# A difference and a product moved from GpSimd to VectorE, with new orders of work on four engines and no semaphore increment ahead of GpSimd's DMA instructions

## The chip, the cores and the metric

One NeuronCore of a Trainium2 chip runs the whole kernel. The metric is the time of one execution on the device in microseconds (us); a run's time is the median of its rounds. The engines are named as in the profile: PE (TensorE, the matmuls), PEld (its weight loads), DVE (VectorE), ACT (ScalarE), POOL (GpSimd) and SP (SyncE, which here only starts DMAs; its queue is SPq).

## What is computed

The input x has 32 sequences of 256 tokens with 128 channels in f32, so 8192 tokens. The reference, cut to what matters:

```python
xn = layernorm(x)
s  = rwkv_block(xn)                      # recurrent attention, then channel mixing
g  = silu(mixture_of_experts(xn))
return x + s * g

def rwkv_block(x):
    h  = ln(x) * ln1_w + ln1_b
    hx = shift(h)                        # h of the token before
    xk = h * tmk + hx * (1 - tmk)        # xv, xr the same way
    k, v, sr = xk @ kw, xv @ vw, sigmoid(xr @ rw)
    x = x + (sr * wkv(k, v)) @ ow.T      # wkv: a scan over the 256 tokens
    h = ln(x) * ln2_w + ln2_b ; hx = shift(h)
    kk = square(relu(mix(h, hx, f_tmk) @ f_kw.T))
    return x + sigmoid(mix(h, hx, f_tmr) @ f_rw.T) * (kk @ f_vw.T)

def mixture_of_experts(x):               # 8 experts, top 1, plus a shared one
    e, score = argmax(x @ gate_w.T), sigmoid(max(x @ gate_w.T))
    return swiglu(x, shared) + swiglu(x * score, expert[e])
```

## The kernel before

The tokens are cut into 16 chunks of 512 (two sequences each), and every buffer of a chunk is 128 partitions by 512. Each engine has a program written out by hand: a long list of calls such as `key(4)` or `expert_slot(-2)`, each of which issues the few instructions of one step for one chunk c (or one expert tile n), behind the semaphore waits that it needs. An engine runs its list strictly in order. So a call whose wait isn't met holds up all that stands behind it on that engine.

Three stretches follow each other, and overlap. First every chunk is normalised, transposed and routed: DVE makes the statistics, POOL takes a power for the inverse root (`first`, L1584), ACT writes xn, PE transposes and makes the router's logits, and DVE finds each token's row in a table sorted by expert (s_pos, once in four chunks). POOL then sends the rows of xn to that table in HBM by 64 indirect DMAs (`scatter_rows`, L1613), 16 for each s_pos. Beside it the first chunks go through attention and the shared expert. When all 64 have landed, SP loads tiles of 128 rows back (xs), and in the second stretch 71 expert tiles go through PE, ACT, DVE and POOL: POOL scales the loaded rows by their score (`scale_rows`, L1620), PE transposes and multiplies them (`expert_slot`), and POOL sends the result out by an indirect DMA (`expert_rows_out`, L1625). Between the slots the attention and the channel mixing of chunks 2 to 13 are woven in. The third stretch joins both halves of the answer and stores it (`final_sum`, `final_part`, `final_store`).

For one chunk of the attention the order of steps is: `make_z1` (DVE), `z1_transpose` (PE), `make_h1` (ACT, L954), the difference D1 = h - hx (`make_d1` on POOL, L1590), the three mixes XK, XV, XR (`time_mixes` on DVE, L2057), `key`, `value`, `receptance` (PE), the scans and exponentials (`running_max`, `differences`, `state_b`, `state_a`, `den_and_num` on DVE, `decays` on ACT), the logarithm and inverse of the denominator (`inverse_of_den`, ACT, L977 and L979), `make_tn` (DVE, L2115), the product RW = NUM * LQ (`make_rw` on POOL, L1606), `attention_out` (PE, L398), and `make_x2` (DVE, L2125 to L2135), whose inverse root is POOL's again (`rstd_of_x2`, L1599). All of these buffers but a few exist once, so the next chunk waits until they are read.

`settle(eng)` adds one to a semaphore that nobody waits for. It stands on POOL between the wait and the DMA instruction in `scatter_rows` (64 times), `expert_rows_out` (71 times) and `final_store` (13 times), and on DVE in two other places.

Of the kernel before, what the change touches and what calls it, by code (L numbers as in the profile page):

```python
# [48 lines left out]
def program(nc, x, vecs, cst, att_w, f_kw, f_vw, gate_w, sh_up, sh_dn, ex_w, out):  # L49
# [7 lines left out]
    with ctx:  # L57
# [134 lines left out]
        def vec(n):  # L192
            return VEC[:, n:n + 1]
# [143 lines left out]
        def _(pe):  # L337
            def first_transpose(c):
                pe.wait_ge(s_xn, c + 1)
# [6 lines left out]
            def logits(c):  # L346
                pe.wait_ge(s_xt, c + 1)
# [24 lines left out]
            def key(c):  # L372
                pe.wait_ge(s_mix, 3 * c + 1)
                nc.tensor.matmul(BK[:, :], part(ATT, 0, CH), XK[:, :], start=True, stop=True).then_inc(s_k, 1)
# [16 lines left out]
            def attention_out(c):  # L391
                pe.wait_ge(s_rw, c + 1)
# [20 lines left out]
            def ffn_key(c, q):  # L413
                if q == 0:
# [21 lines left out]
            def shared_down(m):  # L436
                pe.wait_ge(s_hs, 2 * m + 2)
# [19 lines left out]
            def shared_part(m, q):  # L457
                if q == 0:
# [59 lines left out]

            pe.wait_ge(s_w, 16 * 2)
            first_transpose(0)  # L520
            z1_transpose(0)
            pe.wait_ge(s_wu, 16)
            shared_part(0, 0)
            first_transpose(1)
            pe.wait_ge(s_wc, 16 * 2)
            logits(0)
            shared_part(0, 1)
            pe.wait_ge(s_wd, 16)
            shared_part(1, 0)
            first_transpose(2)  # L530
            logits(1)
            pe.wait_ge(s_wa, 16)
            key(0)
            first_transpose(3)
            logits(2)
            logits(3)
            receptance(0)
            first_transpose(4)
            shared_part(1, 1)
            logits(4)  # L540
            first_transpose(5)
            shared_part(2, 0)
            logits(5)
            first_transpose(6)
            routing_prefix(0)
            value(0)
            logits(6)
            shared_part(2, 1)
            first_transpose(7)
            logits(7)  # L550
            shared_part(3, 0)
            first_transpose(8)
            z1_transpose(1)
            shared_part(3, 1)
            first_transpose(9)
            logits(8)
            shared_part(4, 0)
            first_transpose(10)
            logits(9)
            first_transpose(11)  # L560
            key(1)
            routing_prefix(1)
            first_transpose(12)
            shared_part(4, 1)
            logits(10)
            first_transpose(13)
            logits(11)
            logits(12)
            value(1)
            shared_part(5, 0)  # L570
            first_transpose(14)
            receptance(1)
            logits(13)
            shared_part(5, 1)
            routing_prefix(2)
            first_transpose(15)
            z1_transpose(2)
            shared_part(6, 0)
            key(2)
            pe.wait_ge(s_half, 1)  # L580
            attention_out(0)
            shared_part(6, 1)
            logits(14)
            receptance(2)
            logits(15)
            shared_part(7, 0)
            routing_prefix(3)
            z1_transpose(3)
            shared_part(7, 1)
            shared_part(8, 0)  # L590
            z2_transpose(0)
            value(2)
            shared_part(8, 1)
            shared_part(9, 0)
            shared_part(9, 1)
            key(3)
            ffn_receptance(0)
            value(3)
            pe.wait_ge(s_wf, 16 * 2)
            ffn_key(0, 0)  # L600
            ffn_key(0, 1)
            ffn_value(0, 0)
            ffn_key(0, 2)
            z1_transpose(4)
            ffn_key(0, 3)
            ffn_value(0, 1)
            attention_out(1)
            shared_part(10, 0)
            ffn_value(0, 2)
            receptance(3)  # L610
            shared_part(10, 1)
            z2_transpose(1)
            shared_down(10)
            ffn_value(0, 3)
# [4 lines left out]
            key(4)  # L619
            ffn_key(1, 3)  # L620
            ffn_value(1, 0)
            ffn_value(1, 1)
            ffn_value(1, 2)
            attention_out(2)
            ffn_value(1, 3)
            z1_transpose(5)
            expert_slot(-2)
            receptance(4)
            expert_slot(-1)
            value(4)  # L630
            expert_slot(0)
            expert_slot(1)
            expert_slot(2)
            z2_transpose(2)
            expert_slot(3)
            expert_slot(4)
            ffn_receptance(2)
            ffn_key(2, 0)
            key(5)
            ffn_key(2, 1)  # L640
            expert_slot(5)
            ffn_key(2, 2)
            expert_slot(6)
            ffn_key(2, 3)
            expert_slot(7)
            attention_out(3)
            value(5)
            expert_slot(8)
            ffn_value(2, 0)
            ffn_value(2, 1)  # L650
            expert_slot(9)
            ffn_value(2, 2)
            ffn_value(2, 3)
            receptance(5)
            z1_transpose(6)
            z2_transpose(3)
            expert_slot(10)
            expert_slot(11)
# [3 lines left out]
            key(6)  # L662
            ffn_key(3, 2)
            ffn_key(3, 3)
            expert_slot(12)
            value(6)
            receptance(6)
            attention_out(4)
            ffn_value(3, 0)
            expert_slot(13)  # L670
            ffn_value(3, 1)
            ffn_value(3, 2)
            ffn_value(3, 3)
            z1_transpose(7)
            expert_slot(14)
# [2026 lines left out]
```

## Time and profile before

| what | us |
|---|---|
| time, median of 3 runs | 472.0 (471.44 to 476.53) |
| the profiled execution, span from first to last instruction | 482.7 |
| busy in that span: PE | 435.8 (90%) |
| busy: DVE | 405.1 (84%) |
| busy: ACT | 344.8 (71%) |
| busy: POOL | 312.6 (65%) |

The profile is of one execution of its own, which was slower than each of the timed ones: its span alone is 10.7 us over the median and 6.2 us over the slowest of the three. What lies around the span isn't in the trace. Busy time of PE counts pipelined matmuls with modelled ends, so a PE that is busy need not be at its peak.

### The profile page before, as it was taken

What the parts mean: (1) busy time and instruction counts of PE and PEld (TensorE: products, weight loads), DVE (VectorE), ACT (ScalarE), POOL (GpSimd) and SP (SyncE); (2) the same over time, 40 slices, a digit from 0 to 9 for tenths busy, and PEclk for the clock granted to TensorE, in tenths of its full rate; (3) what the DMA queues carried; (4) which work ended last, traced back from release to release, by engine and by line L of the source; (5) the groups of instructions that cost most, each with busy time, mean ns of one, the idle gap of its engine ahead of it and who ended that gap; (6) DMA issues with size and microseconds to landing.
All of it is one profiled execution on the core that took longest, in us unless ns stands there. A gap on an engine that the chain in (4) does not pass through costs nothing. (4 is left out here: it accounts for less than half of the span.)

```text
span 482.7 us, 9423 instructions
## 1 busy us (share of the span) xinstructions
PE 435.8 (90%) x2635; PEld 328.2 (68%) x2635; DVE 405.1 (84%) x905; ACT 344.8 (71%) x669; POOL 312.6 (65%) x300
## 2 busy tenths in 40 slices
PE   2998889966897999989999999998899999789995
PEld 1665666633464778687977878786779695547673
DVE  4798977946996899999998887989987999988474
ACT  4687756624676959877896969785877887965743
POOL 6326887572888668748778677769586976337230
PEclk9998966997999999999999999999999999989998
DMA  8221671110361156335445553546545560689632
GB/s 242 67 79 55 176 295 40 35 45 17 88 202 41 51 141 201 110 115 158 143 145 169 174 152 116 176 134 189 152 142 172 168 175 19 161 175 186 67 37 73
DMA packets 55202, 61.30 MB, mean 127 GB/s; under 512 B 5920, under 2 KB 43297, under 8 KB 55088
## 3 DMA queue, kind: packets, MB, share of 16 engines
q1 hardware_dynamic: 43536, 48.71, 34.5%
q0 software_dynamic: 11184, 11.94, 11.2%
q8 instruction: 21, 0.34, 0.3%
q14 instruction: 29, 0.24, 0.2%
q10 hardware_dynamic: 432, 0.08, 0.1%
HBM read 46.97 MB, written 17.59 MB: 134 GB/s over the span
## 5 line engine op out<-in xcount | busy, mean ns | idle before, releaser
L1625 POOL DMA_INDIRECT routed_out<-xh,xs x71 | 86.2, 1214 | 24.2 <-issue 15.2
L486 PEld LDWEIGHTS bank_ring<-xh,ew 128*128 128x128 f32 x568 | 70.6, 192 | 16.9 <-issue 14.4
L1613 POOL DMA_INDIRECT tokens_by_expert<-xn,pos x64 | 67.7, 1058 | 19.6 <-issue 17.3
L486 PE MATMUL bank_ring<-xh,ew 128*128 128x128 f32 x568 | 75.8, 276 | 3.5 <-DVE hx L2189 3.4
L431 PEld LDWEIGHTS bank_out<-fvw,kk 128*128 128x128 f32 x512 | 62.2, 192 | 10.7 <-issue 10.2
L431 PE MATMUL bank_out<-fvw,kk 128*128 128x128 f32 x512 | 64.6, 275 | 0.6 <-ACT kk L1013 0.6
L1620 POOL TENSOR_SCALAR xs<-xs 128x128 f32<-128x128 f32 x71 | 60.0, 850 | 6.8 <-DMA xs<-tokens_by_expert 5.2
L500 PE MATMUL bank_ring<-ew,hx 128*128 128x128 f32 x284 | 43.3, 275 | 0.0
L1044 ACT ACTIVATE xh<-bank_ring 128x256 f32<-128x256 f32 (+1 forms) x75 | 27.6, 368 | 17.5 <-PE bank_ring L500 11.2
L1013 ACT ACTIVATE kk<-rk 128x512 f32<-128x512 f32 x64 | 39.3, 625 | 0.4
L500 PEld LDWEIGHTS bank_ring<-ew,hx 128*128 128x128 f32 x284 | 37.6, 192 | 1.0 <-issue 0.5
L1599 POOL TENSOR_TENSOR x_sm<-x_sm,minus_half 128x4 f32<-128x4 f32 x16 | 19.6, 1227 | 27.7 <-DVE x_sm L2135 27.5
L986 ACT ACTIVATE z<-x,x_sm 128x128 f32<-128x128 f32 x64 | 26.3, 483 | 11.8 <-DVE x_sm L2140 10.2
L2189 DVE TENSOR_TENSOR hx<-px,bank_ring 128x256 f32<-128x256 f32 x71 | 28.6, 411 | 6.8 <-ACT px L1034 5.8
L421 PE MATMUL bank_fa<-xk,fkw 128*128 128x512 f32 x64 | 33.6, 607 | 0.8 <-DVE xk L2151 0.8
L421 PE MATMUL bank_fb<-xk,fkw 128*128 128x512 f32 x64 | 33.6, 607 | 0.1
L1637 POOL DMA_DIRECT2D out<-xn x13 | 17.1, 1509 | 24.0 <-DVE xn L2207 17.8
L1590 POOL TENSOR_TENSOR d<-h 128x512 f32<-128x512 f32 x16 | 17.7, 1106 | 22.4 <-ACT h L954 22.3
L1034 ACT ACTIVATE px<-bank_ring 128x256 f32<-128x256 f32 x71 | 26.5, 381 | 7.3 <-PE bank_ring L486 6.5
L470 PE MATMUL bank_ring<-xt,sup 128*128 128x512 f32 x44 | 26.9, 699 | 5.2 <-ACT tg L1023 3.1
L925 ACT ACTIVATE xn<-xi,nb,rs 128x128 f32<-128x128 f32 x64 | 26.2, 484 | 5.3 <-DVE nb L1948 5.3
L441 PEld LDWEIGHTS bank_ring<-sdn,hs 128*128 128x128 f32 x176 | 22.1, 200 | 10.1 <-DVE hs L2170 7.2
(181 smaller groups left out, 1080.3 us busy)
## 6 DMA issues: line engine op xcount, KB each, us to landing
ew<-ex_w SPq DMA_DIRECT2D x71, 384.0 KB
xi<-x SPq DMA_DIRECT2D x19, 256.0 KB, 2.9
xs<-tokens_by_expert SPq DMA_DIRECT2D x71, 66.0 KB
ew<-routed_out SPq DMA_DIRECT2D x16, 256.0 KB, 3.3
out<-x SPq DMA_DIRECT2D x2, 1664.0 KB
out<-xn POOLq DMA_DIRECT2D x13, 256.0 KB, 6.2
routed_out<-xh,xs POOLq DMA_INDIRECT x71
tokens_by_expert<-xn,pos POOLq DMA_INDIRECT x64
```

The costliest lines, as they stand in the source:

```text
L421: nc.tensor.matmul((FA, FB)[q % 2][:, :], part(FKW, q, P), XK2[:, :], start=True, stop=True)\
L431: last = nc.tensor.matmul(part(BO, j, CH), KK[:, q * CHUNK + j * P:q * CHUNK + (j + 1) * P], part(FVW, q, CH), start=(q + j == 0), stop=(q ...
L470: nc.tensor.matmul(ring(5 * m + 3 * q + 1)[:, :], part(SUP, EQ + q, P), part(XT, m, CHUNK), start=True, stop=True).then_inc(s_su, 1)
L486: last = nc.tensor.matmul(part(GU[n % 2], q, P), part(w, q, P), xt[:, 0:P], start=True, stop=True)
L500: last = nc.tensor.matmul(BX[:, P:P + CH], part(h, q, P), part(w, 2 * EQ + q, CH), start=(q == 0), stop=(q == EQ - 1))
L1013: nc.scalar.activation(part(KK, q, CHUNK), part(RK, q % 2, CHUNK), ACT.Square).then_inc(s_kk, 1)
L1034: nc.scalar.activation(PX[n % 2][:, :], GU[n % 2][:, 0:EF], ACT.Silu).then_inc(s_px, 1)
L1044: nc.scalar.activation(XH[n % NXH][:, a:b], BX[:, a:b], ACT.Copy).then_inc(s_xh, 1)
L1613: nc.gpsimd.indirect_dma_start(xs_dram, bass.IndirectOffsetOnAxis(ap=POS[:, t:t + 1], axis=0), XN[:, t * XROW:(t + 1) * XROW], None).then_ ...
L1620: nc.gpsimd.tensor_scalar(xs[:, 0:CH], xs[:, 0:CH], xs[:, CH + 1:CH + 2], None, ALU.mult).then_inc(s_xsc, 1)
L1625: nc.gpsimd.indirect_dma_start(routed_dram, bass.IndirectOffsetOnAxis(ap=XS[(n - 2) % NXS][:, CH:CH + 1].bitcast(i32), axis=0), XH[n % NXH ...
L2189: nc.vector.tensor_tensor(HX[n % NHX][:, :], PX[n % 2][:, :], GU[n % 2][:, EF:2 * EF], ALU.mult)\
```

## The change

Two instructions of every chunk move from POOL to DVE: the difference D1 is now issued at the head of `time_mixes`, and `make_rw` is a DVE call. The mixes wait each for their own reader of the chunk before (s_k, s_v, s_r) in place of the last one. `settle` is gone from POOL's three DMA steps; DVE keeps its own. The inverse roots `second_rstd(0)` and `(1)` are both on POOL (of them (1), over three chunks, was a logarithm and an exponential on ACT). Some waits that stood in the lists are now in the functions, at the first call; `state_a` and `state_b` wait for the chunk before's `den_and_num`, and ACT's `shared_out` for the chunk's logits. The lists of PE, ACT, POOL and DVE are in a new order throughout; SP's is the same. The calls are otherwise the same in kind and number, but ACT loads a table 40 times in place of 38.

```diff
             def shared_out(m):
+                act.wait_ge(s_lg, m + 1)
                 act.wait_ge(s_sd, m + 1)
...
-            def make_d1(c):
-                pool.wait_ge(s_h1, c + 1)
-                if c > 0:
-                    pool.wait_ge(s_mix, 3 * c)
-                nc.gpsimd.tensor_tensor(batches(D1[:, :]), now(H1), before(H1), ALU.subtract).then_inc(s_d1, 1)
-
-            def second_rstd_of_first():
-                b = R2_PARTS[1] * TPC
-                pool.wait_ge(s_v2, 3)
-                nc.gpsimd.tensor_tensor(R2[:, 0:b], V2[:, 0:b], NH[:, 0:b], ALU.pow).then_inc(s_r2, 2)
+            def second_rstd(k):
+                a, b = R2_PARTS[k] * TPC, R2_PARTS[k + 1] * TPC
+                pool.wait_ge(s_v2, 3 * k + 3)
+                nc.gpsimd.tensor_tensor(R2[:, a:b], V2[:, a:b], NH[:, 0:b - a], ALU.pow).then_inc(s_r2, 2)
...
-            def make_rw(c):
-                pool.wait_ge(s_tn, c + 1)
-                pool.wait_ge(s_iq, c + 1)
-                if c > 0:
-                    pool.wait_ge(s_att, c)
-                nc.gpsimd.tensor_tensor(RW[:, :], NUM, LQ[:, :], ALU.mult).then_inc(s_rw, 1)
-
             def scatter_rows(t):
+                if t == 0:
+                    pool.wait_ge(s_tok, 1)
                 if t % GT == 0:
                     pool.wait_ge(s_pos, t // GT + 1)
                     pool.wait_ge(s_sc, t // GT + 1)
-                settle(pool)
                 nc.gpsimd.indirect_dma_start(
...
             def expert_rows_out(n):
                 pool.wait_ge(s_xh, n + 3)
-                settle(pool)
                 nc.gpsimd.indirect_dma_start(
...
                     pool.wait_ge(s_fv, p + 1)
-                    settle(pool)
                     nc.gpsimd.dma_start(rows(out, m), xn(m), accum_op=ALU.add).then_inc(s_out[p % 4], 16)
...
-            scatter_rows(41)
-            make_d1(3)
-            scatter_rows(42)
...
             def time_mixes(c):
+                dve.wait_ge(s_h1, c + 1)
+                nc.vector.tensor_tensor(batches(D1[:, :]), now(H1), before(H1), ALU.subtract).then_inc(s_d1, 1)
                 dve.wait_ge(s_d1, c + 1)
-                if c > 0:
-                    dve.wait_ge(s_r, c)
-                for dst, m in ((XK, V_TMK), (XV, V_TMV), (XR, V_TMR)):
+                for dst, m, read in ((XK, V_TMK, s_k), (XV, V_TMV, s_v), (XR, V_TMR, s_r)):
+                    if c > 0:
+                        dve.wait_ge(read, c)
                     nc.vector.scalar_tensor_tensor(batches(dst[:, :]), batches(D1[:, :]), vec(m), before(H1),
                                                    ALU.mult, ALU.add).then_inc(s_mix, 1)
...
             def state_b(c):
                 dve.wait_ge(s_e1, c + 1)
+                if c > 0:
+                    dve.wait_ge(s_num, c)
                 dve.wait_ge(s_e2, c + 1)
...
+            def make_rw(c):
+                dve.wait_ge(s_tn, c + 1)
+                dve.wait_ge(s_iq, c + 1)
+                if c > 0:
+                    dve.wait_ge(s_att, c)
+                nc.vector.tensor_tensor(RW[:, :], NUM, LQ[:, :], ALU.mult).then_inc(s_rw, 1)
```

POOL's program, before, from the 36th scatter to the first scaled tile (tokens_by_expert is the table of the scatter, d the difference, rw the product, x_sm the inverse root of `rstd_of_x2`, xs a loaded tile):

```order
L1613 DMA tokens_by_expert<-xn,pos 67456x132 x7
L1590 TENSOR_TENSOR d<-h 128x512
L1613 DMA tokens_by_expert<-xn,pos 67456x132 x10
L1606 TENSOR_TENSOR rw<-den_num,lq 128x512
L1613 DMA tokens_by_expert<-xn,pos 67456x132 x4
L1599 TENSOR_TENSOR x_sm<-x_sm,minus_half 128x4
L1613 DMA tokens_by_expert<-xn,pos 67456x132 x3
L1606 TENSOR_TENSOR rw<-den_num,lq 128x512
L1613 DMA tokens_by_expert<-xn,pos 67456x132 x4
L1590 TENSOR_TENSOR d<-h 128x512
L1613 DMA tokens_by_expert<-xn,pos 67456x132
L1620 TENSOR_SCALAR xs<-xs 128x128
```

The same place on POOL now, from the 17th scatter on (the code's lines have moved, L1619 is the scatter, L1611 `rstd_of_x2`, L1626 `scale_rows`):

```order
L1619 DMA tokens_by_expert<-xn,pos 67456x132 x21
L1611 TENSOR_TENSOR x_sm<-x_sm,minus_half 128x4
L1619 DMA tokens_by_expert<-xn,pos 67456x132 x18
L1611 TENSOR_TENSOR x_sm<-x_sm,minus_half 128x4
L1619 DMA tokens_by_expert<-xn,pos 67456x132 x9
L1626 TENSOR_SCALAR xs<-xs 128x128 x2
L1611 TENSOR_TENSOR x_sm<-x_sm,minus_half 128x4
```

Of the steps between the scatters only the two inverse roots are left; the second of them stands in front of the last nine scatters.

DVE's program, before, at the mixes of chunk 6 (d of L2148 is the channel mixing's own difference, which was on DVE all along; hx the gated half of an expert tile):

```order
L2148 TENSOR_TENSOR d<-h 128x512
L2151 SCALAR_TENSOR_TENSOR xr<-d,vectors,h 128x512
L2151 SCALAR_TENSOR_TENSOR xk<-d,vectors,h 128x512
L2189 TENSOR_TENSOR hx<-px,bank_ring 128x256
L2099 TENSOR_TENSOR q_and_q_value<-q_and_q_value,bank_v 128x512
L2057 SCALAR_TENSOR_TENSOR xk<-d,vectors,h 128x512
L2057 SCALAR_TENSOR_TENSOR xv<-d,vectors,h 128x512
L2057 SCALAR_TENSOR_TENSOR xr<-d,vectors,h 128x512
L2110 TENSOR_TENSOR den_num<-bb_aa,q_and_q_value 128x1024
```

DVE's program now at the mixes of chunk 6 (L2096 is `make_tn`, L2026 the difference, L2104 the product, L2177 hx):

```order
L2096 SCALAR_TENSOR_TENSOR den_num<-tr,den_num 128x512
L2026 TENSOR_TENSOR d<-h 128x512
L2031 SCALAR_TENSOR_TENSOR xk<-d,vectors,h 128x512
L2031 SCALAR_TENSOR_TENSOR xv<-d,vectors,h 128x512
L2031 SCALAR_TENSOR_TENSOR xr<-d,vectors,h 128x512
L2104 TENSOR_TENSOR rw<-den_num,lq 128x512
L2128 SCALAR_TENSOR_TENSOR x_sm<-x_mv,x_sm 128x4
L2177 TENSOR_TENSOR hx<-px,bank_ring 128x256 x2
```

The difference now stands right ahead of its three mixes, and the product some four instructions behind `make_tn`, so that ACT has that long for the inverse.

## Rows read from the trace of the kernel before

**Rows 1.** Windows: length, busy PE, PEld, DVE, ACT, POOL, granted clock, DMA share, GB/s.

```profile
0.00:20.00 20.00, 10.86 (x36) 6.41 (x37) 11.12 (x53) 12.67 (x25) 10.82 (x22) 1.00 0.58 173
20.00:160.00 140.00, 120.58 (x589) 79.97 (x588) 113.20 (x327) 88.87 (x166) 91.57 (x85) 0.90 0.29 95
160.00:420.00 260.00, 250.24 (x1730) 204.54 (x1730) 238.09 (x447) 206.83 (x414) 190.33 (x178) 1.00 0.50 146
420.00:482.70 62.70, 54.12 (x287) 37.32 (x285) 42.66 (x81) 36.39 (x65) 19.86 (x16) 0.95 0.66 105
```

**Rows 2.** POOL's groups from 40 to 157.2 us: count | busy, mean ns | idle before, releaser.

```profile
L1613 POOL DMA_INDIRECT tokens_by_expert<-xn,pos x64 | 67.7, 1058 | 19.6 <-issue 17.3 <-DVE pos L2017 2.3
...
L1590 POOL TENSOR_TENSOR d<-h 128x512 f32<-128x512 f32 x4 | 4.2, 1046 | 12.8 <-ACT h L954 12.8
L1606 POOL TENSOR_TENSOR rw<-den_num,lq 128x512 f32<-128x512 f32 x3 | 3.9, 1309 | 0.1
```

**Rows 3.** Timeline of POOL around the scatter's end: start, us, instruction, idle before.

```profile
119.75 1.04 POOL L1590 TENSOR_TENSOR d<-h 128x512 f32<-128x512 f32 x1 [9.12 <-ACT h L954]
...
135.38 1.28 POOL L1606 TENSOR_TENSOR rw<-den_num,lq 128x512 f32<-128x512 f32 x1
...
141.66 2.04 POOL L1599 TENSOR_TENSOR x_sm<-x_sm,minus_half 128x4 f32<-128x4 f32 x1
...
155.64 1.48 POOL L1613 DMA_INDIRECT tokens_by_expert<-xn,pos  x1 [0.17 <-issue]
161.22 1.14 POOL L1620 TENSOR_SCALAR xs<-xs 128x128 f32<-128x128 f32 x1 [4.10 <-DMA xs<-tokens_by_expert]
```

**Rows 4.** Timeline of ACT: the inverse of chunk 1's denominator.

```profile
123.28 0.63 ACT L979 ACTIVATE lq<-lq 128x512 f32<-128x512 f32 x1
```

**Rows 5.** POOL's groups from 157 to 420 us: the two moved operations.

```profile
L1606 POOL TENSOR_TENSOR rw<-den_num,lq 128x512 f32<-128x512 f32 x12 | 17.0, 1414 | 10.4 <-DVE den_num L2115 4.4 <-ACT lq L979 3.2 <-PE bank_fb L398 1.8
...
L1590 POOL TENSOR_TENSOR d<-h 128x512 f32<-128x512 f32 x11 | 12.5, 1134 | 8.4 <-ACT h L954 8.3
```

**Rows 6.** DVE by line: ns min/median/max, of like operations and of five others.

```profile
L2148 DVE TENSOR_TENSOR d<-h x16: 667/682/693, 126.5 to 466.7; 128x512 f32<-128x512 f32 x16
...
L2207 DVE TENSOR_TENSOR xn<-xt,xn x16: 680/684/694, 417.5 to 478.5; 128x512 f32<-128x512 f32 x16
...
L2162 DVE SCALAR_TENSOR_TENSOR xn<-xi,x x16: 691/693/2393, 152.9 to 477.7; 128x512 f32<-128x512 f32 x16
...
L2049 DVE TENSOR_TENSOR z<-xn,r x16: 659/688/2303, 9.5 to 379.7; 128x512 f32<-128x512 f32 x16
...
L2151 DVE SCALAR_TENSOR_TENSOR xk<-d,vectors,h x16: 745/748/2126, 127.8 to 468.1; 128x512 f32<-128x512 f32 x16
...
L1948 DVE SCALAR_TENSOR_TENSOR nb<-mv,rs x16: 139/155/1772, 6.7 to 76.1; 128x4 f32<-128x4 f32 x16
...
L2079 DVE TENSOR_SCALAR dd<-dd,vectors x16: 485/488/1858, 34.6 to 409.9; 128x512 f32<-128x512 f32 x16
```

**Rows 7.** The last five lines again as groups of the whole span: count | busy, mean ns.

```profile
L2162 DVE SCALAR_TENSOR_TENSOR xn<-xi,x 128x512 f32<-128x512 f32 x16 | 16.4, 1024 | 0.5
...
L2151 DVE SCALAR_TENSOR_TENSOR xk<-d,vectors,h 128x512 f32<-128x512 f32 x16 | 13.9, 869 | 0.0
...
L2049 DVE TENSOR_TENSOR z<-xn,r 128x512 f32<-128x512 f32 x16 | 13.8, 864 | 7.8 <-remote 7.1 <-POOL r L1595 0.7
...
L2079 DVE TENSOR_SCALAR dd<-dd,vectors 128x512 f32<-128x512 f32 x16 | 9.5, 591 | 0.6
...
L1948 DVE SCALAR_TENSOR_TENSOR nb<-mv,rs 128x4 f32<-128x4 f32 x16 | 4.1, 256 | 2.8 <-POOL rs L1584 2.8
```

**Rows 8.** Timeline of DVE at 58 us.

```profile
57.75 1.77 DVE L1948 SCALAR_TENSOR_TENSOR nb<-mv,rs 128x4 f32<-128x4 f32 x1
```

**Rows 9.** Timeline of POOL at 58 us.

```profile
58.44 1.05 POOL L1590 TENSOR_TENSOR d<-h 128x512 f32<-128x512 f32 x1
```

**Rows 10.** POOL's scaling of expert rows by line: ns min/median/max.

```profile
L1620 POOL TENSOR_SCALAR xs<-xs x71: 594/778/2031, 161.2 to 387.6; 128x128 f32<-128x128 f32 x71
```

More of the change, by code:

```diff
@@ L1104, in _ @@
-            inverse_of_den(0)
-            first_xn(14)
-            nc.scalar.preload_act_table_set("silu_and_others")
-            shared_part(5, 0)
+            shared_part(2, 1)
+            first_xn(10)
+            first_xt(8)
+            make_h1(1)
+            receptance(0)
+            first_xn(11)
+            shared_part(3, 0)
+            shared_part(3, 1)
+            first_xt(9)
+            first_xt(10)
+            shared_part(4, 0)
+            first_xn(12)
+            shared_part(4, 1)
@@ L1108, in _ @@
+            scores(1)
+            first_xt(11)
+            logs()
+            decays(1)
+            inverse_of_den(0)
+            make_h1(2)
+            first_xt(12)
+            silus()
+            shared_part(5, 0)
+            first_xn(13)
+            shared_part(5, 1)
+            first_xn(14)
+            first_xt(13)
+            halve_output_weights()
             first_xn(15)
-            receptance(1)
             first_xt(14)
-            shared_part(5, 1)
             scores(2)
-            make_h1(2)
@@ L1651, in _ @@
             first(9)
[L1652 removed]
+            first(10)
+            first(11)
             scatter_rows(0)
             scatter_rows(1)
[L1655 removed]
             scatter_rows(2)
@@ L1658, in _ @@
             scatter_rows(4)
-            first(11)
             scatter_rows(5)
+            first(12)
             scatter_rows(6)
@@ L1677, in _ @@
             scatter_rows(18)
-            first(15)
             scatter_rows(19)
@@ L2303, in _ @@
+            expert_rows(1)
+            keep_logits(10)
+            weighted_values(1)
+            make_z1(3)
+            first_bias(13)
+            state_b(1)
+            present_value(1)
+            first_bias(14)
+            shared_part(5, 0)
+            make_rw(0)
+            state_a(1)
             keep_logits(11)
-            shared_part(4, 1)
             expert_choice(2)
+            keep_logits(12)
+            shared_part(5, 1)
             first_bias(15)
-            state_b(1)
@@ L2380, in _ @@
             expert_slot(5)
-            differences(5)
-            present_value(4)
-            make_z1(6)
-            expert_slot(6)
             den_and_num(4)
+            make_z1(7)
             make_x2(3)
             make_tn(4)
+            time_mixes(6)
+            make_rw(4)
+            bias_of_x2(3)
+            expert_slot(6)
             expert_slot(7)
+            make_s(2)
+            expert_slot(8)
+            present_value(5)
+            channel_mixes(3)
+            state_b(5)
```

1562 lines of the change are left out of this document (764 added, 798 removed).

## The prediction, made before the changed kernel was run

> **What bounds the kernel now.** I read the busy times by stretch first, then what POOL did and waited for while it sent rows to the sorted table, then DVE's durations by line, minimum and median beside the mean, and last the two engines side by side in time. The first view splits the run. From 160 to 420 us PE is busy 250.2 of 260 us and DVE 238.1 [rows 1]: PE sets the pace there, and DVE stands so close behind it that work added to DVE could take over. From 20 to 160 us nobody is full: PE 120.6 of 140, DVE 113.2, POOL 91.6, ACT 88.9, and PE's granted clock is 0.90 on average [rows 1], that is, partly its lower level of 1.2 GHz. This stretch waits on chains, and here the order of the lists, and who blocks whom, is worth most. The last stretch is PE back to back with its last results going through DVE.
>
> One chain of the first stretch is plain on POOL. Between 40 and 157 us it sends the 64 scatters, 67.7 us busy, and the two operations that now leave cost it 4.2 us (four differences) and 3.9 us (three products), and 12.8 us of waiting for h ahead of the differences [rows 2]. The worst case is the difference of chunk 3: POOL stood 9.12 us for it, with 22 scatters queued behind, none of which needed h [rows 3]. The last scatter began at 155.64, and the first expert rows came to be scaled at 161.22, after a wait for their load of 4.10 us [rows 3]. So the second stretch can't begin before POOL is through. It worked the other way too: the inverse for the product of chunk 1 was done at 123.28 + 0.63 = 123.9 us [rows 4], and POOL made that product at 135.38, some 11.5 us later, from behind its scatters [rows 3].
>
> **The change part by part.** *POOL loses 32 instructions.* In the first stretch that is 4.2 + 3.9 + 12.8 = 20.9 us of the scatter's path [rows 2]. It can't all come through. The inverse root of chunk 1 now stands before the last nine scatters; before, it ran at 141.66 [rows 3], and it needs the product of chunk 1 and PE's output projection. If those came no earlier, the nine scatters (a scatter's mean of 1058 ns and its gap of about 17.3 / 63 = 0.27 us, so 1.33 each [rows 2]) would end near 141.7 + 1.1 + 12 = 155, as today: 1 to 2 us gained. If the product comes the 11.5 us earlier that its inputs allow, they end near 144. I take the middle, 8 us earlier, for the expert rows. PE has to be ready as well: it must do the same matmuls as before ahead of the slots, and has about 140 - 120.6 = 19 us of idle time to lose and up to 10% of 140 us in the lower clock [rows 1]. So for this stretch I take 8 us off the end, bounds 17 off (the 20.9 less a few us for the waits that come next) and 3 on (a new order that waits worse).
>
> *DVE gains 32 instructions.* The same difference on DVE, of the channel mixing, takes 682 ns in the median, and a product of two SBUF operands of that size 684 [rows 6]: 16 x 0.682 + 16 x 0.684 = 21.9 us.
>
> *DVE gets time back.* Five lines of DVE have a mean far over their median [rows 6, 7]: 16 x (1024 - 693) = 5.3 us, 16 x (864 - 688) = 2.8, 16 x (869 - 748) = 1.9, 16 x (591 - 488) = 1.6, 16 x (256 - 155) = 1.6, together 13.3 us. The case at 58 us shows why: an operation on 128x4 that takes 155 ns was under way from 57.75 to 59.52, and POOL's difference from 58.44 to 59.49 [rows 6, 8, 9]; both end within 0.03 us. With the 512-wide operations gone from POOL, most of that time returns; POOL's scaling, 71 times at a median of 778 ns, stays and can hold DVE too [rows 10]. I take 10 of the 13.3 us, bounds 0 and 16 (smaller lines of the kind are left out of the five). Net, DVE carries 21.9 - 10 = 12 us more, between 6 and 22.
>
> The Trainium skill ("SBUF — State Buffer", Who interferes with whom) says that VectorE and GpSimd share one port pair, that an instruction of VectorE with two SBUF inputs contends with a GpSimd instruction that reads SBUF, and that the loser blocks fully. By that rule the trace agrees with the case above, which ends with POOL's. It also speaks against this change: 32 more two-input instructions of VectorE can now block the scaling on POOL. Its spread from 594 to 2031 ns [rows 10] shows that something holds it already; by the rule it would grow, and as POOL is 190 of 260 us busy, the sum would stay as it is.
>
> *In the second stretch* 12 products and 11 differences leave POOL, 17.0 + 12.5 = 29.5 us of its 190.3 [rows 1, 5], and 23 x 0.683 = 15.7 us come to DVE, less 23/32 of the 10 us, so 8.5 net: DVE would be busy 238.1 + 8.5 = 246.6 of 260 us, still under PE's 250.2 [rows 1]. The wait for h that stood 8.3 us on POOL, and the products' 10.4 us [rows 5], move to an engine with less slack, but the product stands some instructions behind its inputs there. PE's idle time is 10 us in all here, so little is to be won; I take 1 us lost, bounds 6 won and 11 lost.
>
> *The increments go.* 148 are removed. The gap ahead of a scatter is 0.27 us, named as issue time [rows 2], and no row tells how much of it is the increment: between 0 and 17.3 us of POOL over the 64 scatters. I take 0, since after a tensor operation, with the same increment, the gap is 0.17 [rows 3], so it goes with the DMA before it rather than with the increment; if some of it goes, the scatter ends earlier still, which is in the bound of 17.
>
> *The third stretch.* PE is the chain; two products and a difference move from POOL to DVE, which is busy 42.7 of 62.7 us [rows 1]. I take 1 us off for the new order, bounds 3 either way.
>
> The sum against the profiled execution: -8 + 1 - 1 = -8 us, 482.7 to 474.7 of span. The median of the runs shown, 472.0, is 10.7 us shorter than that span; the same 8 us are taken from it: 464 us, 1.7% less.
>
> **The rivals.** *DVE becomes the bound (slower).* If nothing of the blocked time comes back, because the port is now contended by the new two-input operations and the scaling, DVE carries 238.1 + 15.7 = 253.8 of 260 us in the second stretch [rows 1], more than PE, and each chunk's product holds the matmuls behind it. This decides once less than about 5 of the 13.3 us return: then 15.7 less 23/32 of what returns is over the 12.1 us by which DVE lies under PE. DVE would keep its own 260 - 238.1 = 22 us of waiting, since its inputs come from the others, so the price is the whole 15.7 us: 472 + 15.7 - 8 - 1 = 479 us. For it: the two engines are 12 us apart. Against it: the cases of blocking end with POOL's differences and products.
>
> *The wait only changes its place (no change).* The scatter ends with the inverse root of chunk 1, and if PE reaches the projection of that chunk no earlier, the expert rows come 1 to 2 us earlier, and 472 - 2 + 1 = 471 us is the result. For it: the nine scatters behind that wait. Against it: the 11.5 us for which the product lay ready.
>
> *The low clock goes too (much faster).* The clock's share of 0.90 over 140 us [rows 1] means up to 14 us of matmul time at the lower level. It is at that level in the stretch where PE waits most; if the new order keeps PE fed there, up to 9 of the 14 come on top: 455 us. For it: from 160 to 420 us, where PE is busy without a break, the clock is 1.00 [rows 1]. Against it: PE was busy for much of the first stretch too, and still lost it.
>
> *The increments were the gap.* Then the 17.3 us come off POOL's scatter; PE can follow only as far as its own idle time, so this is the 455 us of the rival before.
>
> **How the numbers follow.** A difference of about 1% is what a measurement of this kernel can tell from none. My forecast (459 to 467) has 0.42, the two much faster ones together 0.18, the one without change 0.22, the slower one 0.18. So faster by over 1% (under 467.3) is 0.60, within 1% 0.22, slower (over 476.7) 0.18. The range that leaves out no more than the outer half of the slower case and the outer half of the much faster one goes from 453 to 478.
>
> **What would show it.** Right: no long wait for h on POOL, the last scatter begun near 148 rather than 155.6; the means of the five DVE lines near their medians; DVE's busy time up by about 12 us in all; the first scaled rows some 8 us earlier, and the whole shift kept to the end. Wrong: POOL idle before its second inverse root for about as long as it was for h; PE's idle time in the second stretch grown past its 10 us with DVE's product or difference named ahead of it; a span shorter while the second stretch is as long as before would show the first stretch alone to be the gain, as forecast; a scatter gap of far less than 0.27 us would show the increments' part.

## The result, and the profile after

The changed kernel takes 449.0 us (448.42 to 451.51) against 471.7 us before: ratio 0.954, 95% interval 0.951 to 0.958. The forecast was 464 us, with 453 as the low end. The direction was right, the size was not.

A second profile of the kernel before ("before again" below) is the first thing to look at: its span is 468.9 us, 13.8 us shorter than that of the profile the prediction was made from. So there are three profiles to compare. I cut each at two marks that PE's timeline shows: the beginning of the first and of the last matmul on an expert tile (`xs`). Windows of the kernel before, again (length, busy PE, PEld, DVE, ACT, POOL, granted clock, DMA share, GB/s):

```profile
0.00:150.50 150.50, 127.09 (x650) 85.39 (x651) 123.76 (x385) 104.02 (x196) 104.06 (x109) 0.95 0.35 113
150.50:379.70 229.20, 223.87 (x1562) 184.54 (x1561) 207.71 (x391) 182.15 (x367) 173.27 (x165) 1.00 0.51 151
379.70:468.90 89.20, 77.38 (x427) 53.72 (x426) 68.45 (x131) 58.25 (x107) 35.56 (x27) 0.97 0.58 109
```

The same of the changed kernel:

```profile
0.00:141.00 141.00, 119.87 (x644) 80.88 (x644) 125.98 (x398) 103.39 (x195) 98.15 (x101) 1.00 0.37 120
141.00:369.50 228.50, 226.16 (x1593) 187.30 (x1594) 213.30 (x418) 186.94 (x376) 146.18 (x146) 1.00 0.49 152
369.50:446.60 77.10, 70.92 (x401) 50.42 (x399) 64.80 (x124) 53.47 (x100) 26.91 (x23) 0.99 0.67 127
```

The 22.3 us of span went at both ends: 9.5 before the first expert tile, 0.7 in the middle, 12.1 behind the last tile. The middle is as long as before although PE does some 31 more matmuls there: work that used to stand behind the last tile, and a little of what stood before the first, now lies between the slots. Behind it 26 matmuls fewer are left (427 to 401), PE is busy 6.5 us less and idle 5.6 us less (11.8 to 6.2).

POOL's path to the last scatter, before again (40 to 144.3 us; count, busy, mean ns, idle before):

```profile
L1613 POOL DMA_INDIRECT tokens_by_expert<-xn,pos x64 | 68.3, 1067 | 19.7 <-issue 17.4 <-DVE pos L2017 2.3
...
L1590 POOL TENSOR_TENSOR d<-h 128x512 f32<-128x512 f32 x4 | 4.2, 1052 | 0.1
L1606 POOL TENSOR_TENSOR rw<-den_num,lq 128x512 f32<-128x512 f32 x3 | 3.9, 1288 | 0.1
L1599 POOL TENSOR_TENSOR x_sm<-x_sm,minus_half 128x4 f32<-128x4 f32 x2 | 2.5, 1244 | 1.1 <-DVE x_sm L2135 1.1
```

Against [rows 2] the 12.8 us of waiting for h are gone with nothing changed: the run without increments, whose lists are the same, has 1.0 us of them, so they belonged to that one execution. What the two operations usually cost POOL here is 4.2 + 3.9 = 8.1 us. In the changed kernel (timelines of POOL and PE, for [rows 3]):

```profile
122.17 1.04 POOL L1611 TENSOR_TENSOR x_sm<-x_sm,minus_half 128x4 f32<-128x4 f32 x1
...
125.14 0.66 PE L412 MATMUL bank_fb<-consts,z 128*128 128x128 f32 x4 [2.02 <-ACT z L993]
...
134.76 1.43 POOL L1619 DMA_INDIRECT tokens_by_expert<-xn,pos  x1 [0.30 <-issue]
140.27 0.61 POOL L1626 TENSOR_SCALAR xs<-xs 128x128 f32<-128x128 f32 x1 [4.09 <-DMA xs<-tokens_by_expert]
141.03 0.30 PE L507 MATMUL bank_ring<-consts,xs 128*128 128x128 f32 x1 [0.24 <-POOL xs L1626]
```

The last scatter begins at 134.76, against 155.64 in [rows 3] but 143.04 in the second profile. The second inverse root (122.17) waits for nothing. But PE waits for it: the root ends at 123.21, ACT makes z of chunk 1 from it (L993), and PE stands idle for 2.02 us until z is there at 125.14. From there on PE works almost without a break, and takes the first tile as soon as POOL has scaled it.

DVE, lines that answer to [rows 6], the two new ones, and POOL's scaling [rows 10] (ns min/median/max):

```profile
L2150 DVE SCALAR_TENSOR_TENSOR xn<-xi,x x16: 691/693/786, 126.4 to 441.6; 128x512 f32<-128x512 f32 x16
L2021 DVE TENSOR_TENSOR z<-xn,r x16: 667/686/794, 14.5 to 344.7; 128x512 f32<-128x512 f32 x16
L2139 DVE SCALAR_TENSOR_TENSOR xk<-d,vectors,h x16: 744/747/859, 105.2 to 430.6; 128x512 f32<-128x512 f32 x16
L2026 DVE TENSOR_TENSOR d<-h x16: 679/684/777, 19.1 to 373.6; 128x512 f32<-128x512 f32 x16
L2104 DVE TENSOR_TENSOR rw<-den_num,lq x16: 660/685/707, 68.1 to 416.7; 128x512 f32<-128x512 f32 x16
L1626 POOL TENSOR_SCALAR xs<-xs x71: 592/637/1822, 140.3 to 360.1; 128x128 f32<-128x128 f32 x71
```

The maxima of over 2 us are gone from these DVE lines. DVE is busy 404.1 us, 32 instructions and 21.9 us of new work included, against 399.9 in the second profile and 405.1 in the one read: 17.7 and 22.9 us of blocked time came back.

### The profile page after: what moved, and what is told of

The parts are those of the page before. It is cut to its first block, busy times and chain, and to the rows that moved or that the text cites. A ratio compares the mean times of both kernels' runs of the same rounds, so it can differ in the third digit from the quotient of the medians.

```text
span 446.6 us, 9276 instructions
## 1 busy us (share of the span) xinstructions
PE 416.9 (93%) x2635; PEld 318.6 (71%) x2635; DVE 404.1 (90%) x937; ACT 343.8 (77%) x669; POOL 271.2 (61%) x269
## 4 chain that ended last, share of the span: by engine, by line
PE 55%; POOL 21%; issue 9%; DVE 6%; DMA 4%; ACT 3%; SPq 2%; POOLq 0%; DVEq 0%; ACTq 0%
POOL tokens_by_expert L1619 15%; PE bank_ring L500 12%; PE bank_out L441 9%; PE bank_ring L514 6%; PE bank_fb L431 5%; PE bank_fa L431 5%; PE bank_fb L418 3%; PE bank_fb L406 2%; PE bank_ring L529 2%; PE bank_ring L463 2%; PE bank_ring L466 2%; POOL xs L1626 2%; PE bank_k L380 2%; DVE bs L1905 2%; POOL x_sm L1611 2%
## 5 line engine op out<-in xcount | busy, mean ns | idle before, releaser
L1630 POOL DMA_INDIRECT routed_out<-xh,xs x71 | 83.4, 1174 | 36.9 <-ACT xh L1052 22.6
L1619 POOL DMA_INDIRECT tokens_by_expert<-xn,pos x64 | 69.8, 1091 | 20.6 <-issue 18.4
L1626 POOL TENSOR_SCALAR xs<-xs 128x128 f32<-128x128 f32 x71 | 55.9, 794 | 37.8 <-DMA xs<-tokens_by_expert 37.0
L441 PE MATMUL bank_out<-fvw,kk 128*128 128x128 f32 x512 | 63.5, 275 | 0.0
L1611 POOL TENSOR_TENSOR x_sm<-x_sm,minus_half 128x4 f32<-128x4 f32 x16 | 19.7, 1231 | 38.8 <-DVE x_sm L2123 38.7
L431 PE MATMUL bank_fb<-xk,fkw 128*128 128x512 f32 x64 | 34.5, 620 | 0.0
L993 ACT ACTIVATE z<-x,x_sm 128x128 f32<-128x128 f32 x64 | 26.3, 485 | 6.8 <-DVE x_sm L2128 6.5
L2177 DVE TENSOR_TENSOR hx<-px,bank_ring 128x256 f32<-128x256 f32 x71 | 28.2, 412 | 1.0 <-ACT px L1042 0.9
L453 PEld LDWEIGHTS bank_ring<-sdn,hs 128*128 128x128 f32 x176 | 20.9, 192 | 10.6 <-DVE hs L2158 8.0
L1602 POOL TENSOR_TENSOR rs<-ve,minus_half 128x4 f32<-128x4 f32 x16 | 17.7, 1108 | 17.4 <-DVE ve L1914 17.3
```

The costliest lines, as they stand in the source:

```text
L431: nc.tensor.matmul((FA, FB)[q % 2][:, :], part(FKW, q, P), XK2[:, :], start=True, stop=True)\
L441: last = nc.tensor.matmul(part(BO, j, CH), KK[:, q * CHUNK + j * P:q * CHUNK + (j + 1) * P], part(FVW, q, CH), start=(q + j == 0), stop=(q ...
L1611: nc.gpsimd.tensor_tensor(SM2[:, TPC:2 * TPC], SM2[:, 0:TPC], NH[:, 0:TPC], ALU.pow).then_inc(s_rs2, 1)
L1619: nc.gpsimd.indirect_dma_start(xs_dram, bass.IndirectOffsetOnAxis(ap=POS[:, t:t + 1], axis=0), XN[:, t * XROW:(t + 1) * XROW], None).then_ ...
L1626: nc.gpsimd.tensor_scalar(xs[:, 0:CH], xs[:, 0:CH], xs[:, CH + 1:CH + 2], None, ALU.mult).then_inc(s_xsc, 1)
L1630: nc.gpsimd.indirect_dma_start(routed_dram, bass.IndirectOffsetOnAxis(ap=XS[(n - 2) % NXS][:, CH:CH + 1].bitcast(i32), axis=0), XH[n % NXH ...
```

## The experiments

Ratios are to the kernel before, with 95% intervals; times are medians. "Marks" are PE's first expert tile, the middle, and the rest from the last tile on, in us.

```
kernel                                 us     ratio                 marks
before again                           470.8  (one run)             150.5 / 229.2 / 89.2
before without increments              471.0  0.999 (0.995, 1.003)  151.1 / 229.3 / 87.5
old lists, both on VectorE             472.3  1.000 (0.996, 1.004)  150.2 / 228.8 / 91.1
  + second root three scatters later   471.6  1.000 (0.996, 1.003)  149.6 / 228.8 / 88.4
  + PE's gaps filled                   470.6  0.999 (0.995, 1.003)  150.6 / 228.8 / 90.9
  + PE's gaps filled, half the width   469.5  0.993 (0.988, 0.997)  147.6 / 229.6 / 90.0
old lists, chunks 0 to 12 on VectorE   469.9  0.996 (0.992, 0.999)  151.7 / 229.6 / 87.4
  + second root three scatters later   469.1  0.996 (0.993, 0.998)  149.8 / 229.6 / 87.4
new lists, both on GpSimd              466.7  0.988 (0.981, 0.996)  149.2 / 235.4 / 80.2
new lists, chunks 0 to 3 on GpSimd     456.8  0.970 (0.965, 0.975)  147.6 / 231.1 / 77.2
new lists, chunks 4 to 15 on GpSimd    460.1  0.977 (0.973, 0.982)  145.2 / 235.7 / 79.1
new lists, difference on GpSimd        459.4  0.971 (0.962, 0.979)  147.6 / 231.9 / 77.0
new lists, product on GpSimd           455.5  0.962 (0.955, 0.970)  144.0 / 230.5 / 78.7
changed kernel                         449.0  0.954 (0.951, 0.958)  141.0 / 228.5 / 77.1
  with increments                      447.9  0.948 (0.943, 0.954)  140.7 / 227.2 / 77.1
  + 32 idle powers on GpSimd           460.8  0.972 (0.964, 0.981)  153.7 / 228.8 / 78.1
  + 64 idle products on GpSimd         461.4  0.974 (0.966, 0.982)  151.3 / 228.8 / 78.5
  + 128 idle products on GpSimd        483.9  1.028 (1.023, 1.034)  161.7 / 240.2 / 79.9
```

**The increments, and a second profile.** In one kernel they are left out of the kernel before, in the other put back into the changed one; the third is the kernel before as it is.

```diff
-                settle(pool)
                 nc.gpsimd.indirect_dma_start(
```

> The kernel before with nothing changed but the 148 increments in front of GpSimd's DMA instructions, which are left out. Three theories of the 22.7 us (471.7 to 449.0) by which the changed kernel is shorter: operations (the two moved operations themselves: the scatter's path on POOL and VectorE's blocked time), order (the new lists, whichever engine has the two operations) and increments. Operations and order: 472 us within 1% (467 to 476), the scatter's gap stays near 0.27 us. Increments: the gap falls, by up to 17.3 us over the 64 scatters, and the time goes to 455 to 462 us.

> The changed kernel with the 148 increments put back. Operations and order: 449 us within 1% (444.5 to 453.5), the gap ahead of a scatter stays at 0.30 us. Increments: 455 us or more, with a larger gap.

> The kernel before, unchanged, for a second profile of it. If the profile on which the prediction rests was one odd execution, the span is near 468 us, the last scatter begins near 143.7 us (as in the run without increments) rather than at 155.64, and the first expert rows are scaled near 149 us rather than at 161.22. If it was a usual one, all three come again within 2 us.

No difference that can be measured, either way. Under the old lists POOL's issue time ahead of the scatters is 17.4 us with them (second profile) and 17.4 without; under the new lists it is 18.3 with them and 18.4 without, 0.28 to 0.30 us a gap. The second profile has 468.9 us of span, the last scatter at 143.04 and the first rows scaled at 148.75, all three as expected if the profile read first was an odd one.

**Operations or lists.** One kernel moves the two operations under the old lists (`state_a` and `state_b` get their wait for `den_and_num` with them), the other moves them back under the new. So "new lists" stands for all else that was changed: the order, the second roots on POOL, the split waits and the increments.

```diff
 # old lists, both on VectorE
-            make_d1(c)                     # POOL's list
-            make_rw(c)                     # POOL's list
             def time_mixes(c):
+                dve.wait_ge(s_h1, c + 1)
+                nc.vector.tensor_tensor(batches(D1[:, :]), now(H1), before(H1), ALU.subtract).then_inc(s_d1, 1)
+            make_rw(c)                     # VectorE's list
 # new lists, both on GpSimd: the same in reverse
```

> The lists of the kernel before, with only the difference and the product taken from POOL to VectorE (the difference at the head of the mixes, the product at the first place of VectorE's list where its inputs were there in the trace of before). Operations: most of the gain, 450 to 459 us; the last scatter begins 15 to 21 us earlier than 155.64 and VectorE's busy time does not grow. Order: little of it, 467 to 476 us. The rival of the prediction, VectorE as the bound: 479 us.

> The lists of the changed kernel, with the difference and the product given back to POOL, each at the place in POOL's list where VectorE began it in the trace of the changed kernel. Operations: 460 to 470 us; POOL's scatter takes 8 us longer at least (4 differences of 1.05 us and 3 products of 1.31 us) and VectorE is blocked for some 15 to 21 us again, its lines' means over their medians. Order: 449 to 454 us, with the same means over medians but no longer run.

Neither theory holds alone: the operations by themselves bring nothing, the lists by themselves about 5 us, both together 22.7 (ratios 1.000, 0.988 and 0.954). Under the old lists the saved 8.1 us first met a wait of POOL in front of the second root (timeline), which runs at 128.8 us there as in the second profile of before:

```profile
128.81 1.45 POOL L1599 TENSOR_TENSOR x_sm<-x_sm,minus_half 128x4 f32<-128x4 f32 x1 [3.87 <-DVE x_sm L2116]
```

The next two take away what was seen there, the third does both.

```diff
 # second root later (POOL's list)
-            rstd_of_x2(1)
             scatter_rows(56)
             scatter_rows(57)
             scatter_rows(58)
+            rstd_of_x2(1)
 # chunks 13 to 15 stay on POOL
+                if c in (0, 1, 2, 3, 4, 5, 6, 7, 8, 9, 10, 11, 12):
+                    dve.wait_ge(s_h1, c + 1)
```

> The old lists with both operations on VectorE, and one call of POOL's list moved: the inverse root of chunk 1 stands three scatters later. In the run without that, POOL waited 3.87 us in front of it, at 128.81 us, the same time as in the kernel before, and the last scatter began at 140.96. If that wait is what keeps the scatter's path from getting shorter, the last scatter begins near 137 us and the time is 467 to 469 us. If PE can't use earlier expert rows under these lists, the scatter ends earlier and the time stays at 471 to 474 us.

> The old lists with both operations on VectorE for chunks 0 to 12, and on POOL as before for chunks 13 to 15. With all 16 on VectorE the third stretch was 100.8 us long against 95.4 in the kernel before. If the last three chunks are the cause, 95 us again and 466 to 468 us in all. If the old lists lose it whoever makes these, 471 to 474 us.

> Both at once. If both causes hold and add up, 461 to 464 us, so that the operations alone are worth some 9 us under the old lists; the rest of the 22.7 us is then the new lists' part. If neither holds, 471 to 474 us.

With the wait gone POOL scales the first tile 4.2 us earlier (141.88 in place of 146.09), and PE is not there (timelines):

```profile
141.88 1.79 POOL L1620 TENSOR_SCALAR xs<-xs 128x128 f32<-128x128 f32 x2 [4.47 <-DMA xs<-tokens_by_expert]
...
149.57 0.27 PE L493 MATMUL bank_ring<-consts,xs 128*128 128x128 f32 x1
```

So under the old lists PE sets the start of the slots, near 150 us, whenever the rows are ready: with the operations on VectorE it begins the first tile 4.0 to 8.0 us after POOL begins to scale it, and in every run of the new lists 0.8 to 1.8 us after. One thing that comes earlier under the new lists can be named. The input of chunk 1's inverse root is ready at 119.6 us (DVE, L2123) in the changed kernel and at 128.2 (L2116) in this run. Which calls bring that about is open. The last three chunks matter little, 2.4 us of the time, so that the second and the third run lie between the outcomes that were expected: the 5.4 us that I had asked about came from the mark (POOL's last scaled tile); by PE's last tile it is 1.9, with the clock at its lower level for 10.2 us there instead of 3.4.

**Is PE late by its clock?** Before the first tile the lower level lasts 13.7 us in that run. Two runs fill PE's gaps with matmuls nobody reads; two of the seven places also get a wait, so that the bank they write is free.

```diff
+            def fill(bank, n):
+                for _ in range(n):
+                    nc.tensor.matmul(bank[:, :], part(SUP, 0, P), part(XT, 0, CHUNK), start=True, stop=True)
...
+            fill(FA, 3)
             logits(12)
```

> The old lists with both operations on VectorE and the second inverse root three scatters later, and 12 matmuls of 128x512 added on PE, into banks that are free at the time and whose contents nobody reads, at the seven places where PE stood idle longest between 24 and 108 us (8.2 us of gaps in all; 12 matmuls of some 0.6 us). If the lower clock is why PE is late, it stays at 1.00 over most of that time and PE begins the first expert tile 3 to 6 us earlier than 149.6, 466 to 469 us in all. If PE's list and what it waits for are the reason, the first tile comes at 149 to 152 us, whatever the clock, and the time is 471 to 474 us.

> As the run before with filled gaps, but with 15 matmuls of half the width (128x256, two passes of some 0.22 us each, 6.6 us in all for gaps of 8.2 us). If PE is late by its clock, whatever the lower level gets shorter by comes back as an earlier first tile at half of that: up to 6.8 us earlier than 149.6 if it goes altogether. If it is late by its list and what that waits for, 149 to 150.5 us again though PE's own matmuls get shorter, and its idle time grows by as much; 470 to 472 us. If the lower level stays as long as before, the question stays open.

The first (13 matmuls, not 12) halves the low stretch to 6.8 us, but fills more than the gaps, and settles nothing. The second leaves 3.4 us; windows of it, then of the run without filling (columns as above):

```profile
20.00:40.00 20.00, 19.65 (x115) 14.36 (x113) 18.33 (x91) 13.65 (x31) 6.04 (x6) 0.91 0.22 64
40.00:60.00 20.00, 18.94 (x105) 12.82 (x105) 19.18 (x68) 16.94 (x37) 15.73 (x16) 1.00 0.45 139
60.00:149.60 89.60, 83.36 (x431) 55.16 (x430) 81.07 (x193) 62.66 (x109) 63.53 (x60) 1.00 0.33 109
```

```profile
20.00:40.00 20.00, 18.68 (x110) 14.04 (x109) 18.41 (x92) 13.78 (x31) 6.04 (x6) 0.91 0.23 66
40.00:60.00 20.00, 17.91 (x98) 11.77 (x97) 19.17 (x69) 16.92 (x37) 15.84 (x16) 1.00 0.52 156
60.00:150.00 90.00, 80.06 (x404) 53.29 (x405) 79.52 (x183) 60.98 (x106) 64.31 (x60) 0.94 0.32 104
```

The first tile comes 2.0 us earlier for 10.2 us less at the lower level. PE was 3.0 us ahead at 113 us, and waits took a third of that back. So under the old lists the clock by itself gives about 2 of the 8.6 us that lie between 149.6 and the changed kernel's 141.0. How much it gives under the new lists was not taken apart. Up to the first tile the run without filling has this window:

```profile
0.00:149.60 149.60, 126.72 (x651) 85.58 (x652) 127.63 (x392) 104.11 (x196) 95.98 (x102) 0.95 0.37 115
```

Against it the changed kernel's PE is busy 6.9 us less (119.87, with seven matmuls fewer, at a clock of 1.00) and idle 1.8 us less. Half of 13.7 us at the lower level is 6.8, an estimate of what the clock's two levels make of that busy time. So between 2 and some 7 of the 8.6 us can be the clock's, and the rest the order's. The clock alone does not do it: with the new lists and both operations on GpSimd it is low for only 3.4 us before the first tile, and the tile comes at 149.2.

**What the operations cost on GpSimd under the new lists.** Parts of them go back there, as in the diff above.

> The changed kernel, with the difference and the product of chunks 0 to 3 alone given back to POOL. With all 16 chunks given back the first stretch was 8.1 us longer, the second 6.6 and the third 3.4. Scatter's path (the seven operations lengthen what POOL does before its last scatter): the first stretch again some 8 us longer, the rest as in the changed kernel, 455 to 459 us. Blocked VectorE (a cost by the operation, wherever it is): 4 of 16 chunks of the whole 17.6 us, 452 to 455 us.

> The changed kernel, with the difference and the product of chunks 4 to 15 alone given back to POOL. Scatter's path: the first stretch as in the changed kernel, last scatter near 135 us, and 449 to 454 us if the later stretches don't care, 457 to 461 us if they lose the 6.6 and 3.4 us that they lost with all 16 given back. Blocked VectorE, by the operation: 12 of 16 chunks of 17.6 us, 461 to 464 us.

> The changed kernel with the 16 differences alone given back to POOL. With both operations there, VectorE waited 14.6 us for the difference in the second stretch and 0.9 us for the product. Chain through POOL: the difference carries most of the 17.6 us, 459 to 465 us here, and the product little. By the operation: half each, 456 to 460 us.

> The changed kernel with the 16 products alone given back to POOL. Chain through POOL: 450 to 454 us. By the operation: half of the 17.6 us, 456 to 460 us.

The parts nearly add up: 7.8 + 11.1 us by chunks, 10.4 + 6.5 by operation, against 17.6 for all. The 10.4 and 6.5 lie between what a chain through POOL and what a price by the operation would give. The price is paid in two places. Before the first tile it is POOL's time, and it reaches PE by two ways: the last scatter comes later (143.31 with all 16 chunks on GpSimd), and so does the second inverse root, which PE waits for (timelines of that run):

```profile
128.14 1.05 POOL L1611 TENSOR_TENSOR x_sm<-x_sm,minus_half 128x4 f32<-128x4 f32 x1
...
131.13 0.66 PE L412 MATMUL bank_fb<-consts,z 128*128 128x128 f32 x4 [2.67 <-ACT z L993]
```

Root and PE both come 6.0 us later than in the changed kernel. With chunks 4 to 15 alone on GpSimd the first tile came 4.2 us later, against the expectation; but the 17th scatter was already over 3 us late there, ahead of every operation that had been given back, so most of the 4.2 is not theirs. In the middle the price is up to 7 us. With all 16 chunks there DVE's first mix waits for the difference (waits of DVE, 149.2 to 384.5 us):

```profile
DVE xk L2074 <- POOL d L1617: 14.6, 10, 2.4
```

**Occupied or blocked?** Work that nobody waits for, at the same places in POOL's list.

```diff
+            def extra():                   # powers: 128x4, once; products: 128x120, twice or four times
+                spent[0] += 1
+                nc.gpsimd.tensor_tensor(EXTRA[:, :], CST[:, K_ONE:K_ONE + TPC], NH[:, 0:TPC], ALU.pow).then_inc(s_extra, 1)
+                pool.wait_ge(s_extra, spent[0])
```

> The changed kernel with work added to POOL for which nobody waits: at each of the 32 places where the run with everything on GpSimd had the difference or the product, four subtractions or multiplications of 128x120 of a constant with itself into a buffer that nobody reads. VectorE keeps the real ones. If POOL's occupation and the blocking of VectorE are what the moved operations cost, the time goes to 462 to 468 us and VectorE's lines have means over their medians again. If it is that the chain of a chunk passed through POOL's queue, 449 to 453 us, with the scatter's end later by the added work alone.

> The changed kernel with 32 powers of 128x4 added to POOL at the places of the two moved operations, each writing a buffer that nobody reads; one such takes about 1.05 us in the traces, as long as a difference of 128x512, but touches 4 columns and not 512. POOL gets 34 to 42 us more to do. If POOL's occupation is the cost of the two operations there, 462 to 467 us, with VectorE's means near their medians. If the cost is that they block VectorE, 449 to 453 us.

> The same places, with two operations of 128x120 at each (a constant subtracted from or multiplied by itself, nobody reads the result): 64 of some 0.64 us, 41 us of POOL in all, as long as the 32 real operations took there, with much more of VectorE's kind of traffic than the powers. Occupation: the same as the powers, 462 to 467 us. Blocking: this one alone is slow, 460 us or more, and VectorE's means go over their medians by some 8 us in all; the powers are not. A chain of a chunk that had to pass through POOL: both stay at 449 to 453 us.

Four products a place were 81.4 us of POOL, twice what I meant to add, and 483.9 us is far outside what was expected. The powers give the clean answer (page, then the groups of POOL):

```profile
PE 426.0 (92%) x2635; PEld 324.6 (70%) x2635; DVE 404.4 (88%) x937; ACT 344.5 (75%) x669; POOL 314.1 (68%) x301
```

```profile
L1617 POOL TENSOR_TENSOR extra<-consts,minus_half 128x4 f32<-128x4 f32 x32 | 42.6, 1332 | 0.4
```

DVE is busy 404.4 us, as without them (404.1), so nothing is blocked, and the time is still 11.8 us longer; the first tile is 12.7 us later, the middle 0.3 longer. PE was ready for that tile and waited 3.17 us for POOL to scale it, so POOL and not PE's clock set its time. The 64 products make DVE busy 409.1 and cost no more. So what counted before the first tile was POOL's occupation ahead of its second root and its last scatter. The blocking of DVE is there and cost little. In the middle the same occupation costs 0.3 us: the powers load POOL there as much as the real operations did (172.2 us busy against 171.0), but the middle is 228.8 us long against 235.4. That leaves the wait for the difference as its price, which the runs suggest and do not isolate.

## Why the prediction missed

- *What bounds which stretch.* PE sets the middle: 227.2 to 229.6 us in every kernel under the old lists, and under the new ones with both operations on VectorE, but for the run with 128 idle products (230.6 in the profile first read). That step held.
- *POOL loses 32 instructions: 20.9 us of its path, 8 taken.* The 12.8 us of waiting in that sum belonged to one execution; 8.1 us remain, and the last scatter came 8.3 us earlier than in the second profile (143.04 to 134.76). The 8 was right by luck, as it was cut from the wrong sum for the wrong reason: the second root waited for nothing under the new lists, whose `attention_out(1)` comes at 113.6 in place of 125.2 us. "PE has to be ready as well" was the condition that decided: under the old lists PE is not ready, and the 8 us are lost.
- *DVE gains 32 instructions, 21.9 us.* Measured: 684 and 685 ns in the median, 21.9 us.
- *DVE gets 10 us back.* It was 17.7, over the bound of 16; DVE carries 4.2 us more, not 12. Under the old lists it was much the same (399.9 + 21.9 against 406.0), so this alone shortens nothing.
- *The second stretch, +1.* It was -0.7.
- *The increments, 0.* Shown in both kernels.
- *The third stretch, -1, bounds 3 either way: this step failed.* It was -12.1. About 9 of that come with the lists alone (89.2 to 80.2) and 3 with the operations. I had looked at the two products and the difference in it, with no row for the 1 us of "new order", and not at what the new lists leave behind the last tile: 26 matmuls fewer, and fewer gaps in PE. My cut lay at 420 us, some 26 us behind the last tile of that profile (393.7), so part of the 12.1 falls into what I called the second stretch. The miss stays: my two terms behind the first tile were +1 and -1, with bounds that reach 9 us off together, and the two measured ones make -12.8.
- *The base.* The working used the span of one execution that was 13.8 us longer than the next.
- *The case at 58 us* [rows 8, 9] shows less than I read from it. DVE's operation had been under way for 0.69 us, over four times its usual 155 ns, when POOL's difference began; only the common end speaks for that difference.
- *The rule of the Trainium skill.* By the Trainium skill ("SBUF — State Buffer", Who interferes with whom) VectorE's two-input instructions contend with GpSimd instructions that read SBUF, and one of them blocks. The trace agrees in part: the 64 products on POOL add 5.0 us to DVE's busy time, but the 32 powers, which read SBUF too, on four columns, add 0.3. The growth of POOL's scaling shows under the old lists (mean 852 to 894 ns) and not under the new (804 to 794); from before to the changed kernel it fell, 852 to 794. Either is small beside the 22.7 us: 42 ns on each of 71 tiles are 3.0.
- *The rivals.* DVE did not become the bound: the middle never grew with the operations on it. The wait that changes its place is what happens under the old lists (3.87 us, and behind it PE). The low clock did go, as the third rival said. Before the first tile it is worth about 2 us by the filled run and at most some 7 by the windows. Behind the last tile the share lost to it fell from 0.03 of 89.2 us to 0.01 of 77.1, so it can be some 2 of the 12.1 us there (an estimate from the windows). The increments were nothing.

What is not settled: which of the moved calls in the new lists makes PE ready earlier and leaves it less behind the last tile, and how much of that is the clock. The runs only show that the lists do it, and that chunk 1's inverse root is on PE's path there.

## What to carry to other kernels

When work is taken off one engine's path, ask in the same stretch whether the next engine's list can use the earlier time; here the same two operations were worth 0 under one order and 17.6 us under the other. And look for each thing that the engine hands on from that path: POOL held up PE by its rows and by one small root. Where a change writes new lists throughout, count by stretch what each list leaves behind its last tile, and price that as its own term. Take a second profile of the same kernel before a wait seen once goes into a sum.

## What was not expected of the hardware

- A power on 4 columns occupies POOL about as long as a difference on 512. In the second profile of before the inverse roots of 128x4 took 1040 ns in the median (L1599) and the differences of 128x512 1052; the 32 idle powers took 1252 (1332 in the mean). Though nobody reads these, they cost 11.8 us.
- Two executions of one kernel differed by 13.8 us of span. In the longer one TensorE's granted clock was at its lower level for 27.3 us before 118 us, in the other for 13.7 us before 112 us. Which came first, the waits or the clock, the traces don't tell.
- Filling PE's gaps with 15 matmuls that nobody reads shortened the lower level before the first tile from 13.7 to 3.4 us.
